# LayerNorm statistics spread over the phase before, and normalisation moved from VectorE to GpSimd, in a two-layer decoder

## The edit

The statistics and the aggregation of a tile become a step of their own (`ln_tile`), which VectorE does as soon as the tile of `X` has its last addition, in the phase before. `ln_end` at the start of the phase is what is left: epsilon, the first guess and three Newton steps instead of four. In the cross and feed-forward phases GpSimd now normalises the tiles; in the feed-forward phases through new steps (`b_pre`, `f_pre`) that come first for each tile. Attention's tiles are still normalised by VectorE.

```diff
 def front_steps(l, b):
-    yield ("stats_a", l, b), LN_COST
+    if l == 0:
+        for t in range(NT):
+            yield ("ln_tile", "a0", b, t), LN_COST // NT
+    yield ("ln_end", f"a{l}", b), 0
...
         yield ("far", n, half), 600
+        if n % NG == NG - 1:
+            for t in range(half * TPB, (half + 1) * TPB):
+                yield ("ln_tile", "x1", n // NG % BATCH, t), 100
...
         yield ("proj", b, t), 2000
+        for j in range(2):
+            yield ("ln_tile", "x0", b, t + j), 0
...
                 yield ("x_out", l, b, t, k), 430 * min(2, nk - k)
+            yield ("ln_tile", f"f{l}", b, t), 0
+    yield ("ln_end", f"x{l}", b), 0
     yield ("x_begin", l, b), START_COST
...
             yield ("b_down", b, t), 1100
+            yield ("ln_tile", "a1", b, t), 0
+    yield ("ln_end", "f0", b), 0
     yield ("b_begin", b), START_COST
-    yield from staged(NT, ((0, 0), (2, 2), (3, 2), (4, 3), (1, 1), (5, 3)), pieces)
+    yield from staged(NT, ((-1, 0), (2, 2), (0, 0), (3, 2), (4, 3), (1, 1), (5, 3)), pieces)
...
+    yield ("ln_end", "f1", b), 0
     yield ("f_begin", b), START_COST
-    yield from staged(NT, ((0, 0), (5, 3), (3, 2), (1, 0), (4, 2), (6, 3), (2, 1), (7, 3)), pieces)
+    yield from staged(NT, ((-1, 0), (5, 3), (3, 2), (0, 0), (1, 0), (4, 2), (6, 3), (2, 1), (7, 3)), pieces)
...
-            def layer_norm_stats(b, s):
-                stats, mv, y, tmp, v = stats_mem[s]
-                for t in range(NT):
-                    st = e.bn_stats(stats[:, t, :], X[:, b, t, :])
-                note(st)
-                after()
-                for t in range(NT):
-                    ag = e.bn_aggr(mv[:, t, :], stats[:, t, :])
-                note(ag)
+            def ln_tile(use, b, t):
+                mv, _ = norm_of(use, b)
+                tile_ready(go, use, b, t)
+                go.wait_ge(dve_own, aggregated[t])
+                note(e.bn_stats(ln_stats[:, t, :], X[:, b, t, :]))
+                after()
+                note(e.bn_aggr(mv[:, t, :], ln_stats[:, t, :]))
+                aggregated[t] = own[0]
+
+            def ln_end(use, b):
+                mv, y = norm_of(use, b)
...
-                for _ in range(4):
+                for n in range(3):
...
+                last.then_inc(norms_known, 1)
...
             def b_norm(b, t):
...
-                xn_b_free(number)
-                note(normed(xn[:, :], b, "b", t))
-                after()
+                go.wait_ge(xn_b_made, number + 1)
...
+            def normed(number, use, b, t):
+                mv, y = norm_of(use, b)
+                if number >= 2:
+                    p, before = divmod(number - 2, NT)
+                    kind, l, bb = PHASES_OF_TILES[p]
+                    if kind == "cross":
+                        go.wait_ge(*full("x_T", l, bb, before))
+                    elif l == 0:
+                        go.wait_ge(b_xq_made, nth["b_norm", bb, before] + 1)
+                    else:
+                        go.wait_ge(f_xq_made, nth["f_round", bb, before] + 1)
+                go.wait_ge(norms_known, norm_number(use, b))
+                e.tensor_scalar(xn_b[number % 2][:, :], X[:, b, t, :], mv[:, t, 0:1], y[:, t:t + 1], ALU.subtract,
+                                ALU.mult).then_inc(xn_b_made, 1)
...
             def x_norm(l, b, t):
-                go.wait_ge(xn_b_made, nth["x_norm", l, b, t] + 1)
+                number = xn_b_uses("cross", l, b, t)
+                normed(number, f"x{l}", b, t)
+                go.wait_ge(xn_b_made, number + 1)
                 go.wait_ge(phase_w_here, phase_w("cross", l, b))
                 e.tensor_tensor(X[:, b, t, :], X[:, b, t, :], cross_mem[l][3], ALU.add).then_inc(bias_added, 1)
```

More of the change, by code:

```diff
@@ L316, in pieces @@
     def pieces(t, stage):
-        if stage == 0:
+        if stage == -1:
+            yield ("b_pre", b, t), 0
+        elif stage == 0:
             yield ("b_norm", b, t), 0
@@ L337, in pieces @@
     def pieces(t, stage):
-        if stage == 0:
+        if stage == -1:
+            yield ("f_pre", b, t), 0
+        elif stage == 0:
             yield ("f_norm", b, t), 0
@@ L525, in build @@
         tern_scale = sb("tern_scale", [P, 3])
-        stats_mem = {s: (sb(f"ln_stats_{s}", [P, NT, 6]), sb(f"ln_mv_{s}", [P, NT, 2]), sb(f"ln_y_{s}", [P, NT]),
-                         sb(f"ln_t_{s}", [P, NT]), sb(f"ln_v_{s}", [P, NT])) for s in "ab"}
+        ln_stats, ln_t, ln_v = sb("ln_stats", [P, NT, 6]), sb("ln_t", [P, NT]), sb("ln_v", [P, NT])
+        ln_y = {s: sb(f"ln_y_{s}", [P, NT]) for s in "axf"}
+        ln_mv = {s: sb(f"ln_mv_{s}", [P, n, NT, 2]) for s, n in (("a0", 1), ("a1", BATCH), ("x", 1), ("f", 1))}
         xn_a = [sb(f"xn_a{i}", [P, 2, C]) for i in range(2)]
@@ L586, in build @@
         xn_a_made, xn_b_made = sem("xn_a_made"), sem("xn_b_made")
+        norms_known = sem("norms_known")
         qk_hi_made, qk_cut = sem("qk_hi_made"), sem("qk_cut")
@@ L710, in cross_tile, with tile_ready, norm_of, norm_number @@
             return (l * BATCH + b) * NT + t
[L712 to L723, removed]
-            else:
-                engine.wait_ge(*empty("x_out", l, b, NT - 1, 0))
+        def tile_ready(engine, use, b, t):
+            if use == "a0":
+                engine.wait_ge(x_here[b], 16)
+            elif use == "a1":
+                engine.wait_ge(*empty("b_down", b, t))
+            elif use == "x0":
+                engine.wait_ge(*empty("proj", b, t // 2 * 2))
+            elif use == "x1":
+                engine.wait_ge(x_powered, 2 * (b * NG + NG - 1) + t // TPB + 1)
+            else:
+                engine.wait_ge(*empty("x_out", int(use[1]), b, t, 0))
+        def norm_of(use, b):
+            s = use[0]
+            return ln_mv[use if s == "a" else s][:, b if use == "a1" else 0], ln_y[s]
+        def norm_number(use, b):
+            return nth["ln_end", use, b] + 1
+        at = {step: i for i, step in enumerate(order)}
+        for b in range(1, BATCH):
+            assert at["x_norm", 0, b - 1, NT - 1] < at["ln_tile", "x0", b, 0]
+            assert at["x_norm", 1, b - 1, NT - 1] < at["ln_tile", "x1", b, 0]
+        assert at["x_norm", 0, BATCH - 1, NT - 1] < at["ln_tile", "x1", 0, 0]
         def xn_b_uses(kind, l, b, t):
@@ L1144, in vector_program @@
             go = Waits(e)
-            own, stats_end = [0], {}
+            own, aggregated = [0], [0] * NT
             def after():
@@ L1159, in begin @@
                 e.tensor_copy(mask_kq[:, :, :], masks_f[:, 1:2, :].to_broadcast([P, TPB, P])).then_inc(masks_made, 1)
-            def layer_norm_stats(b, s):
-                stats, mv, y, tmp, v = stats_mem[s]
-                for t in range(NT):
-                    st = e.bn_stats(stats[:, t, :], X[:, b, t, :])
-                note(st)
+            def ln_tile(use, b, t):
[3 more added lines that the diff above has]
+                note(e.bn_stats(ln_stats[:, t, :], X[:, b, t, :]))
                 after()
-                for t in range(NT):
-                    ag = e.bn_aggr(mv[:, t, :], stats[:, t, :])
-                note(ag)
+                note(e.bn_aggr(mv[:, t, :], ln_stats[:, t, :]))
+                aggregated[t] = own[0]
+            def ln_end(use, b):
+                mv, y = norm_of(use, b)
                 after()
-                note(e.tensor_scalar(v[:, :], mv[:, :, 1:2].rearrange("p t o -> p (t o)"), EPS_LN, None, ALU.add))
-                yi, vi = y[:, :].bitcast(I32), v[:, :].bitcast(I32)
+                note(e.tensor_scalar(ln_v[:, :], mv[:, :, 1:2].rearrange("p t o -> p (t o)"), EPS_LN, None, ALU.add))
+                yi, vi = y[:, :].bitcast(I32), ln_v[:, :].bitcast(I32)
                 after()
@@ L1176, in layer_norm_stats @@
                 note(e.tensor_scalar(yi, yi, -1.0, RSQRT_BITS, ALU.mult, ALU.add))
-                for _ in range(4):
+                for n in range(3):
                     after()
-                    note(e.tensor_tensor(tmp[:, :], y[:, :], y[:, :], ALU.mult))
+                    note(e.tensor_tensor(ln_t[:, :], y[:, :], y[:, :], ALU.mult))
                     after()
-                    note(e.scalar_tensor_tensor(tmp[:, :], tmp[:, :], -0.5, v[:, :], ALU.mult, ALU.mult))
+                    note(e.scalar_tensor_tensor(ln_t[:, :], ln_t[:, :], -0.5, ln_v[:, :], ALU.mult, ALU.mult))
                     after()
[L1183 to L1193, removed]
+                    last = e.scalar_tensor_tensor(y[:, :], ln_t[:, :], 1.5, y[:, :], ALU.add, ALU.mult)
+                    if n < 2:
+                        note(last)
+                last.then_inc(norms_known, 1)
             def norm_a_(l, b, t):
@@ L1199, in norm_a_ @@
                     go.wait_ge(*full("xnT", lb // BATCH, lb % BATCH, 2 * lt))
-                normed(xn_a[t // 2 % 2][:, 0, :], b, "a", t)
-                normed(xn_a[t // 2 % 2][:, 1, :], b, "a", t + 1).then_inc(xn_a_made, 1)
+                mv, y = norm_of(f"a{l}", b)
```

(33 more changed lines are left out.)

## The program it belongs to

```python
def _layernorm(x, axis=-1, eps=1e-05):
    m = jnp.mean(x, axis=axis, keepdims=True)
    v = jnp.var(x, axis=axis, keepdims=True)
    return (x - m) / jnp.sqrt(v + eps)
...
    x = x + _L0_attn_ref(_layernorm(x, axis=-1), L0_attn_w_attn, L0_attn_w_proj)
    x = x + _L0_xattn_ref(_layernorm(x, axis=-1), ctx_768, L0_xattn_Wq, L0_xattn_Wk, L0_xattn_Wv, L0_xattn_Wo, L0_xattn_bo)
    x = x + _L0_ffn_ref(_layernorm(x, axis=-1), L0_ffn_w_gate, L0_ffn_w_up, L0_ffn_w_down)
    x = x + _L1_attn_ref(_layernorm(x, axis=-1), L1_attn_W)
    x = x + _L1_xattn_ref(_layernorm(x, axis=-1), ctx_768, L1_xattn_Wq, L1_xattn_Wk, L1_xattn_Wv, L1_xattn_Wo, L1_xattn_bo)
    x = x + _L1_ffn_ref(_layernorm(x, axis=-1), L1_ffn_w_gate, L1_ffn_w_up, L1_ffn_w_down)
    return x
```

## Baseline

| | before |
|---|---|
| median of 3 runs | 3061.58 us (3059.11 to 3064.3) |
| the profiled execution: own time / span | 3054.64 us / 3053.3 us |
| PE (TensorE matmul) busy | 2419.4 us, 79% |
| DVE (VectorE) busy | 1938.6 us, 63% |
| ACT (ScalarE) busy | 1444.2 us, 47% |
| POOL (GpSimd) busy | 732.4 us, 24% |
| granted TensorE clock, mean share of full speed | 0.896 |

### Its profile

One profiled execution on the slowest core, in us unless ns is written; L12 is line 12 of the kernel. 1 busy time (PEld: TensorE's weight loads), 2 busy tenths in 40 slices (PEclk: granted clock), 3 DMA queues, 4 the chain that ended last, 5 costly groups with the idle time before them and its releaser, 6 DMA issues. The chain is left out here.

```text
span 3053.3 us, 43198 instructions
## 1 busy us (share of the span) xinstructions
PE 2419.4 (79%) x15968; PEld 1411.3 (46%) x16030; DVE 1938.6 (63%) x4585; ACT 1444.2 (47%) x3177; POOL 732.4 (24%) x1088
## 2 busy tenths in 40 slices
PE   4897879868789677788778877868888688978767
PEld 2444435435455343444445544534555355545445
DVE  2655576586475778556866477657646575667667
ACT  2465434335433343243565566645655465756411
POOL 0010012000021002210033322334434353435322
PEclk8998889989899887888999889888979799999889
DMA  6253322102411112211212211121122211210000
GB/s 172 60 121 84 88 77 50 32 23 63 112 27 39 44 36 73 62 31 42 39 36 43 45 44 42 28 65 24 30 48 46 68 33 30 42 51 8 26 29 14
DMA packets 95375, 154.74 MB, mean 51 GB/s; under 512 B 12062, under 2 KB 79782, under 8 KB 88542
## 3 DMA queue, kind: packets, MB, share of 16 engines
q1 hardware_dynamic: 87358, 120.85, 17.6%
q0 software_dynamic: 7808, 31.13, 3.3%
HBM read 102.92 MB, written 49.02 MB: 50 GB/s over the span
## 5 line engine op out<-in xcount | busy, mean ns | idle before, releaser
L1697 ACT ACTIVATE prob<-bank 128x512 f32<-128x512 f32 (+3 forms) x768 | 346.2, 494 | 390.9 <-PE bank L839 198.4
L1275 DVE TENSOR_REDUCE row_max<-bank 128x1 f32<-128x512 f32 (+3 forms) x768 | 385.6, 550 | 199.8 <-PE bank L822 175.1
L1736 ACT ACTIVATE prob<-prob 128x512 f32<-128x512 f32 (+3 forms) x768 | 367.2, 523 | 136.2 <-DVE prob L1326 134.6
L819 PE MATMUL bank<-SK,SQ 102*128 102x512 bf16 (+3 forms) x768 | 246.1, 358 | 96.9 <-DMA SK<-const_ones_rows 40.3
L907 PE MATMUL bank<-SQ,SK 96*128 96x512 bf16 (+3 forms) x768 | 216.3, 353 | 110.5 <-DVE arena L1583 52.4
L1942 POOL TENSOR_TENSOR prob<-prob,Y 128x128 f32<-128x128 f32 x512 | 231.5, 475 | 266.3 <-ACT prob L1736 264.3
L839 PE MATMUL bank<-SQ,SK 105*128 105x512 bf16 (+3 forms) x768 | 249.5, 357 | 51.3 <-DVE row_max L1275 18.6
L1025 PE MATMUL bank<-arena 128*128 128x385 f32 (+2 forms) x640 | 256.7, 529 | 30.8 <-DMA arena<-VO_dram 18.1
L1326 DVE TENSOR_SCALAR prob<-bank 128x512 int32<-128x512 int32 (+3 forms) x384 | 202.4, 550 | 118.1 <-PE bank L907 116.1
L1053 PE MATMUL bank<-arena 128*128 128x256 f32 (+1 forms) x960 | 259.6, 398 | 3.4 <-DVE arena L1420 1.4
L1631 ACT ACTIVATE arena<-bank 128x256 f32<-128x256 f32 (+5 forms) x260 | 131.9, 510 | 201.8 <-PE bank L756 72.9
(11 more groups left out here) (203 smaller groups left out, 4603.8 us busy)
## 6 DMA issues: line engine op xcount, KB each, us to landing
qk_dram<-qk_parts SPq DMA_DIRECT2D x128, 192.0 KB, 2.8
SQ<-qk_dram SPq DMA_DIRECT2D x32, 384.0 KB
SK<-qk_dram SPq DMA_DIRECT2D x32, 384.0 KB
SQ<-qk_dram SPq DMA_DIRECT2D x32, 256.0 KB
SK<-qk_dram SPq DMA_DIRECT2D x32, 256.0 KB
A_dram<-arena SPq DMA_DIRECT2D x48, 154.0 KB
VO_dram<-arena SPq DMA_DIRECT2D x48, 154.0 KB
arena<-fp_gu_dram POOLq DMA_DIRECT2D x4, 1408.0 KB, 7.1
```

Source lines behind the costliest of these rows:

```text
L819: mm = e.matmul(bank[:, 0:width], SQ[s][0:MAX_ROW, h, t * P:(t + 1) * P], SK[s][0:MAX_ROW, h, k0:k0 + width], start=True, stop=True)
L1275: e.reduce_max(row_max[:, h, t, half:half + 1], bank[:, 0:max_width(t, half)], AX.X).then_inc(vector_emptied, 1)
L1697: e.activation(prob[number % NPROB][:, 0:width], bank[:, 0:width], ACT.Exp).then_inc(scalar_emptied, 1)
L1736: e.activation(pr, pr, ACT.Square, bias=EPS_POW / 2, scale=0.5).then_inc(squared, 1)
```

## Timing with the edit

The edit hardly moved the run time (+0.43%).

The changed kernel takes 3075.26 us (median of 20 runs, 3060.91 to 3082.71) against 3061.31 us before (median of 20): a ratio of 1.0043, 95% interval 1.0031 to 1.0054. It is 14 us slower, where 33 us less were forecast. The profiled execution has a span of 3075.2 us at a mean granted clock of 0.883 (0.896 before).

A forecast was written before the change was run, and what follows sets the result against it. TensorE, busy 2419 of 3053 us, was taken to wait for VectorE where the change acts. Terms 31 + 13 - 12 - 8 = 24 us, raised to 33 because banks empty sooner, gave 3028 us, range 2988 to 3064.

The forecast's parts named there:

- the bursts stand on TensorE's path, half of 62 us: At 24 LayerNorm starts, shortening VectorE's statistics bursts saves an estimated 62 us, half counted as exposed: 31 us gained.
- fall into gaps of an engine that is 63% busy: Tile statistics moved into the phases before are not removed but fill VectorE's idle gaps; no cost was charged.
- 13 won, 20 lost: GpSimd's 128 normalisations free 52 us of VectorE, a quarter counted, 13 us; against it charges of 12 and 8 us.
- Both prices per tile: One tile's normalisation was priced at about 0.41 us on VectorE and about 0.73 us on GpSimd, by its bias addition.
- taking its work in order and for hand-overs: GpSimd normalising behind its cross-weight waits: 1.5 us in each of eight cross phases; hand-overs: 2 us in four fp4 phases.
- GpSimd as the gate of each tile: GpSimd, in order and loading weights, gates 128 tiles at 0.4 us: 51 us lost, near 3080 us; slower 0.15.
- The last 9 us of the forecast gain: Freed VectorE also empties banks sooner, so the likeliest gain was put at 33 us, above the sum of 24.

## Review

### Why the prediction was wrong

**The main cause.** The tile statistics, taken out of 24 bursts and put into the phases before, cost more in the new places than in the old. The changed kernel took 3075.26 us; with one step moved, so that a cross phase takes a finished tile's statistics after the next tile's scaling and not before its softmax sum, it took 3060.62 us; with seven of eight tiles' statistics left out as well, 3017.79 us. So the statistics cost 14.6 us by their place in the cross phases and 43 us by being VectorE's work at all, 57 us together, where the prediction counted nothing. In bursts they cost less: the kernel before, with the same seven tiles' statistics left out and one Newton step less, fell from 3060.7 to 3022.4 us, 38 us.

**The change as a chain of runs.** Cutting the bursts: 3061.3 to 3022.4 us, a gain of 39. GpSimd normalising, with the new order of steps: to 3017.8 us, a gain of 4.6. Taking the statistics tile by tile, well placed: to 3060.6 us, a loss of 43. Placing them ahead of the softmax sum in the cross phases, as the change does: to 3075.3 us, a loss of 15. The sum is a loss of 14 us, the measured one. The kernel before came to 3058.9 to 3061.5 us in the sets of runs that this chain joins, so a step of a few microseconds, as the 4.6, is hardly clear of that.

**That the bursts stand on TensorE's path, half of 62 us: right.** 31 us were counted. The run that cut the bursts down took 83 us off VectorE's busy time and became 38 us shorter, 46% of it. Beside attention TensorE's wait behind one burst fell from 4.04 to 0.85 us after the change.

**That the statistics "fall into gaps of an engine that is 63% busy": the step that failed.** The prediction put the spread statistics at nothing; they cost 43 us in the better place and 57 us in the one chosen. VectorE is busy 63% on average, but many of its gaps are waits for TensorE, and TensorE waits for it in turn: before the change VectorE waited 116.1 us for the score products of one kind of attention (L907), and TensorE 36.5 us for VectorE to take their results away (L1326). In the run without seven of eight tiles' statistics VectorE was busy 82 us less up to the end of attention, and that part became 41 us shorter: half of the spread work was on the path. It is no better than a burst: with GpSimd normalising and the statistics in bursts at the phase's start the kernel took 3058.1 us, with the statistics spread and well placed 3060.6 us. Which steps beside attention the spread statistics delayed was not traced.

**A place on the path was not looked for.** In a cross phase VectorE adds a tile to `X` and at once sums the next tile's softmax, for which GpSimd and then TensorE wait. The change put the statistics (0.43 us and 0.18 us) between the two. In the last cross phase, with nothing beside it, TensorE's wait per tile grew from 1.36 to 2.01 us and the phase from 59.0 to 68.0 us; with the statistics behind the scaling the wait was 1.35 us and the phase 61.4 us. Of the nine microseconds 6.7 go with the place of the statistics: behind the first addition to `X` the phase took 53.9 us, against 47.2 us before and 47.2 us with the statistics behind the scaling. About 5 us of them are the longer waits, and 1.7 us one tile's ten output products, which took 3.70 us in place of 2.32 us at the lower level of the clock. The other 2.3 us stand ahead of the first addition, and they go with GpSimd's normalisation: 14.1 us (granted clock 0.69) in the changed kernel, 12.0 us (0.87) with VectorE normalising again, 11.8 us (0.89) before.

**GpSimd: a loss of 7 us counted (13 won, 20 lost), a gain of 4.6 us or less measured against VectorE's normalisation in the old order of steps, and not the cause.** Without seven of eight tiles' statistics it is 3017.8 against 3022.4 us; with them in bursts 3058.1 against 3058.9 us, one Newton step less included. With VectorE normalising again in the changed kernel the time went up to 3092.75 us, not down. Both prices per tile were off. On GpSimd it is 1.22 us, not 0.73 us. On VectorE 0.41 us was the median, but the 128 normalisations kept it busy for 79.7 us before the change, not 52 us: in the last cross phase one takes 0.79 us, where it runs beside GpSimd's scaling (0.99 us). The Trainium skill's GPSIMD Engine Reference, section 4.1 (Engine selection), calls one-input operations on GpSimd roughly line-rate and two-input ones about twice as slow as on VectorE. The trace does not agree for the first: the normalisation, with one tensor input and two scalars by partition, took three times as long as VectorE's median (1.22 against 0.41 us) and longer than GpSimd's own two-input addition of the same size (0.72 us). For taking its work in order and for hand-overs GpSimd was charged 20 us in twelve phases. TensorE's waits that name GpSimd grew by far more, from 57 to 160 us in sum, and those that name VectorE fell from 350 to 276 us; the time did not follow them, since with GpSimd normalising and the statistics in bursts the kernel took 3058.1 us, as before the change. The two longest, 17.4 us at starts of FP4 phases, were mostly not the normalisation's: with VectorE normalising again they were still 15.7 us. And TensorE's waits for the normalisation itself, 49 to 50 us in sum, were the same in the runs of 3060.6 and 3017.8 us. So the rival that the prediction named, GpSimd as the gate of each tile with 3080 us, came near the time for another reason.

**The last 9 us of the forecast gain** (from the sum of 24 us to 33 us, because VectorE "empties banks sooner") had no row behind them, and no run shows them.

**Open:** why VectorE's normalisation together with the early statistics is the slowest of all (3092.75 us, and 3064.6 us with the statistics behind the scaling). Part of the difference is on record: with the statistics behind the scaling, VectorE's normalisation in the last cross phase starts later beside GpSimd's scaling (0.90 us after it, not 0.35 us) and takes 0.38 us, not 0.79 us; over all cross phases it kept VectorE busy for 37.0 us in place of 53.4 us. What these 16 us are worth on the path was not measured. That kernel also keeps the changed order of steps in the feed-forward phases. Who normalises and the new order of steps were never run apart, so the 4.6 us and the 3058.1 us are of both together.

### What to carry to other kernels

Work moved within one in-order engine is not removed: before counting it as free, look for the gap that it is to fill, and ask what that engine's next instruction releases. An average busy share of 63% says nothing of that; leaving the work out altogether, in a kernel made only for timing, measures what it costs on the path. When work is hung behind a producer, put it after the instruction that another engine waits for: moving one step by one place was worth 14.6 us here.

### What the runs showed of the hardware

- A one-input `tensor_scalar` with two per-partition scalars on 128 x 256 float32 takes 1.22 us on GpSimd, a two-input addition of the same size 0.72 us; the order of the two was not expected.
- The same `tensor_scalar` on VectorE takes 0.79 us where it starts 0.35 us after GpSimd's scaling of the probabilities (two inputs, 0.99 us), and 0.38 us where it starts 0.90 us after it: in the last cross phase of the two kernels in which VectorE normalises again, with the early statistics and with the late ones.
- Eight statistics in a row take 2.71 us and eight aggregations 0.64 us, and hold VectorE for 3.42 us (2873.78 - 2870.36, kernel before). Taken tile by tile, with the wait between, four tiles hold it for 2.26 us in the changed kernel (from 2878.38 us to the next small step at 2880.64 us), 0.565 us each, so for eight an estimate is 4.5 us.
